# Requests for transposing the quantised rows, moved behind the weight requests of the following matmul

### What is the reference?

```python
x = L0_attn_q
xn = _layernorm(x, axis=-1)
x = x + _L0_attn_ref(xn, W_q, W_k, W_v, W_o) + _L0_ffn_ref(xn, w1, b1, ln_g, ln_b, w2, b2)

def act_quant(x):
    scale = 127.0 / jnp.clip(jnp.max(jnp.abs(x), axis=-1, keepdims=True), 1e-05)
    q = jnp.clip(jnp.round(x * scale), -128.0, 127.0) / scale
def weight_quant(w):
    scale = 1.0 / jnp.clip(jnp.mean(jnp.abs(w)), 1e-05)
    q = jnp.clip(jnp.round(w * scale), -1.0, 1.0) / scale
def bitlinear158(x, w, b):
    xq = act_quant(rms_norm(x))
    wq = weight_quant(w)
    return jnp.einsum('bsd,od->bso', xq, wq) + b
# feed-forward, inner = 8192:
h = jax.nn.silu(bitlinear158(x, w1, b1))
h = jax.nn.gelu(h, approximate=False)
h = layer_norm(h, ln_g, ln_b)
return bitlinear158(h, w2, b2)
```

### What does the change do?

The two halves of the first rounding and their transposes are no longer put together: "ready" comes behind the two roundings, and their transposes are put at the next piece, which is behind the first F step. The further transposes come two pieces or more behind their rounding. For the last two groups, where no F follows, the pieces are spread over the last steps of Y of group 6 and the first of Y of group 7.

```diff
         for g in range(8):
-            fill = self.pass2(g + 1) if g < 7 else iter(())
+            if g < 7:
+                fill = self.pass2(g + 1)
             self.ffn2(g, fill)
             if g < 6:
                 self.ffn1(g + 2, fill)
-            for _ in fill:
-                pass
+                for _ in fill:
+                    pass
+        assert next(fill, "end") == "end"
...
         self.put("scale", g)
         yield "normed"
-        for u in range(2):
-            self.put("quant", g, u)
-            self.put("tq", g, u)
+        self.put("quant", g, 0)
+        self.put("quant", g, 1)
         yield "ready"
+        self.put("tq", g, 0)
+        self.put("tq", g, 1)
         for u in range(2, 8):
             yield
+            if u % 2 == 0:
+                yield
+                yield
             self.put("quant", g, u)
+            if u % 2:
+                self.put("tq", g, u - 1)
             yield
-            self.put("tq", g, u)
-            if g < 7:
+            if u % 2:
                 yield
+                self.put("tq", g, u)
...
                 if k + 4 < 256:
                     self.put("w2", k + 4)
-                if at != "ready" or (g == 6 and 8 * e + rz > 26):
-                    at = next(fill, None)
-                    if g == 6 and at is None:
-                        at = "ready" if 8 * e + rz > 18 else None
+                slot = 8 * e + rz
+                if at != "ready" or (g == 6 and slot > 21) or g == 7:
+                    at = next(fill, "ready") or at
+                if g == 7:
+                    next(fill, None)
+                    next(fill, None)
```

### What does the profiler show before the change?

The page is one execution under the profiler, slowest core; times in us unless marked ns, Lnnn a source line. Parts: engine busy times, 40 slices in busy tenths (PEclk is TensorE's granted clock), DMA queues, the critical chain, the costliest instruction groups (busy, mean ns, idle before and its releaser), DMA issues.

```text
span 4035.9 us, 48723 instructions; the slowest of 8 cores (3994.2 to 4035.9 us)
## 1 busy us (share of the span) xinstructions
PE 3487.5 (86%) x16532; PEld 1598.6 (40%) x16532; DVE 1708.2 (42%) x2335; ACT 1495.0 (37%) x2030; POOL 613.6 (15%) x914
## 2 busy tenths in 40 slices
PE   5989999999789899688849979699697997979969
PEld 2434444444334444233314434244243443434424
DVE  5656735545631002235523633535337354363451
ACT  3334413466545565363224315124061240512400
POOL 1323330023232200000000110111101111011111
PEclk9999999999889999898979989899898998989989
DMA  9999899979899998889879887788788988789675
GB/s 241 260 267 292 268 225 299 307 257 295 282 298 288 279 264 225 261 246 246 234 213 240 237 223 224 224 219 246 192 225 244 233 240 217 219 237 222 199 210 178
DMA packets 444372, 985.96 MB, mean 244 GB/s; under 512 B 198624, under 2 KB 215264, under 8 KB 436960
## 3 DMA queue, kind: packets, MB, share of 16 engines
q1 hardware_dynamic: 322256, 549.99, 46.6%
q0 software_dynamic: 88032, 317.77, 29.5%
q10 hardware_dynamic: 33840, 115.10, 10.0%
HBM read 858.98 MB, written 115.34 MB: 241 GB/s over the span
## 4 chain that ended last, share of the span: by engine, by line
PE 54%; DMA 23%; issue 7%; DVE 7%; ACT 4%; SPq 3%; POOL 1%; DVEq 0%; ACTq 0%; POOLq 0%
PE F L854 19%; PE Y L889 14%; PE KP L710 10%; DMA WS<-w_in 6%; DMA TR<-tr_in 4%; PE Y L755 4%; PE AT L782 3%; PE Y L870 3%; SPq L1559 3%; DMA w2q_scr<-O 2%; DMA W1B<-w1q_scr 1%; PE AT L835 1%; DMA y<-BA 1%; DMA base_scr<-BS 1%; DMA xn_scr<-XN 1%
## 5 line engine op out<-in xcount | busy, mean ns | idle before, releaser
L889 PE MATMUL Y<-W,Q2T 128*128 128x512 fp8e4 x4096 | 904.7, 384 | 204.8 <-DMA W<-w2q_scr 202.8
L854 PE MATMUL F<-W1B,XQF 128*128 128x512 fp8e4 x3584 | 783.9, 382 | 81.8 <-DMA W1B<-w1q_scr 81.8
L710 PE MATMUL KP<-XT,WKQ 128*128 128x512 bf16 x3072 | 684.7, 386 | 17.1 <-DVE RT2a L1065 11.6
L889 PEld LDWEIGHTS Y<-W,Q2T 128*128 128x128 bf16 x4096 | 403.3, 99 | 705.0 <-issue 235.2
L854 PEld LDWEIGHTS F<-W1B,XQF 128*128 128x128 bf16 x3584 | 351.6, 98 | 513.1 <-issue 95.9
L710 PEld LDWEIGHTS KP<-XT,WKQ 128*128 128x128 bf16 x3072 | 302.9, 99 | 388.0 <-issue 41.9
L1095 DVE SCALAR_TENSOR_TENSOR H<-F,DQ,B 128x512 f32<-128x512 f32 x256 | 191.6, 750 | 624.0 <-PE F L854 587.3
L1239 ACT ACTIVATE O<-WS,nmag 128x1024 fp8e4<-128x1024 f32 x256 | 288.1, 1145 | 289.4 <-DVE WS L965 142.6
L1228 ACT ACTIVATE WS<-WS 128x1024 f32<-128x1024 f32 x248 | 261.7, 1056 | 299.6 <-DMA WS<-w_in 228.5
L1286 ACT ACT_TABLE_LOAD x32 | 41.1, 1283 | 823.3 <-DVE H L1095 823.3
L1125 DVE SCALAR_TENSOR_TENSOR H<-H,HS,GB 128x1024 f32<-128x1024 f32 x256 | 311.8, 1281 | 64.9 <-DMA GB<-g_in 62.1
(11 more groups left out here) (112 smaller groups left out, 2778.6 us busy)
## 6 DMA issues: line engine op xcount, KB each, us to landing
W<-w2q_scr SPq DMA_DIRECT2D x256, 512.0 KB, 5.7
W1B<-w1q_scr SPq DMA_DIRECT2D x224, 512.0 KB, 4.5
WS<-w_in POOLq DMA_DIRECT2D x222, 512.0 KB, 10.5
WS<-w_in ACTq DMA_DIRECT2D x172, 512.0 KB, 9.7
WS<-w_in SPq DMA_DIRECT2D x110, 512.0 KB, 9.9
TR<-tr_in SPq DMA_DIRECT2D x96, 512.0 KB, 13.1
XA<-x_in SPq DMA_DIRECT2D x32, 1024.0 KB, 19.0
B<-b_in POOLq DMA_DIRECT2D x128, 256.0 KB, 5.2
```

What stands on the lines that cost most here:

```text
L710: i = pe.matmul(self.KP[n % 3][:, h * 512:(h + 1) * 512], self.WKQ[j][:, d * 256 + h * 128:d * 256 + h * 128 + 128], xt[..., d * 128:(d + ...
L854: m = pe.matmul(self.FP[2 * (n % 2) + i % 2], self.XQF[i % 2][:, dd * 128:(dd + 1) * 128], self.w1buf(k)[:, d * 512:(d + 1) * 512], start= ...
L889: m = pe.matmul(self.YP[n % 4], self.Q2T[g % 2][:, t * INNER + oc * 128:t * INNER + oc * 128 + 128], self.W2[k % 4][:, o * 512:(o + 1) * 5 ...
```

### How long did it take before?

| | |
|---|---|
| median of 3 runs | 4007.26 us (3996.82 to 4018.42) |
| the profiled execution: time, span | 4037.41 us, 4035.9 us |
| PE busy | 3487.5 us, 86% |
| VectorE busy | 1708.2 us, 42% |
| ScalarE busy | 1495.0 us, 37% |
| the 16 DMA engines moved | 985.96 MB, mean 244 GB/s |
| granted TensorE clock, all cores | 0.939 to 0.943 |

### What was predicted before the run?

PE was taken as starved of w2 weights once in each Y phase, behind SyncE's waiting transposes. Terms 174 + 15 + 12 - 24 = 177 us given back led to 3830 us, range 3795 to 3880.

### Faster or slower?

Faster: a run takes 2.9% less time than it did.

The changed kernel takes 3898.9 us (median of 4 runs, 3882.64 to 3901.39) against 4012.84 us (median of 4 runs, 3996.82 to 4022.34) for the kernel before: a ratio of 0.9711, 95% interval 0.9668 to 0.9755, about 114 us less. It is faster, as was forecast, but the time lies 69 us above the predicted 3830 us and outside the range of 3795 to 3880 us.

What follows compares the result with a forecast made beforehand.

Steps and rivals of the forecast that it cites:

- The starved PE in Y: Y phases, groups 0 to 6: w2 requests stand behind SyncE's waiting transpose; six gaps of 29 us go, 174 us.
- The last two groups: Y of groups 6 and 7: about 14 of group 6's 29 us stay, 15 go; no gain counted in group 7.
- VectorE is then not yet the limit: Y phases: VectorE reaches the first rounding about 95 us after Y began; Y's 512 gapless matmuls need about 111 us.
- What F gives back: F, w1 load of step 5: late behind two transposes in SyncE's queue; 4 us more for six groups, 24 us.
- The half-speed restart: PE after each removed gap: the half-speed restart no longer happens, some 2 us each, 12 us gained.
- Contention: F phases: transposes beside full weight traffic hold SyncE and DMA engines; F starves 30 us a group, 4025 us; slower 0.04.

### Why was the prediction partly right, and where it failed?

The main cause of the measured outcome: the change ended 181 us of PE waiting for w2 (202.8 to 22.1 us on the slowest core), and 82.1 us of new waiting in F, for VectorE to drain F's PSUM banks into the tile H, took back nearly half. The first was forecast, the second was not. "The stretch" below is the time from the start of F of group 1 to the end, and a base tile is what a piece of Y is added to before it is stored as y.

- **The starved PE in Y: right.** The prediction said that SyncE, standing at a transpose that waits for VectorE's rounding, withheld the w2 loads, and that this would go in six of seven groups and shrink in the seventh: 189 us in all. With the change those six Y phases run with gaps of 7.4 us on w2 in all, two of them with none (512 matmuls in 110.67 and 110.90 us), and the waits on w2 fell by 180.7 us.
- **The last two groups: right on what stays, partly by luck on what goes.** The prediction kept 14 of 29 us in Y of group 6, at the w2 load of step 27. The trace has one w2 wait of 13.8 us at that step, and 5.8 us for transposed rows early in Y of group 7. But the 29 us were the mean of seven groups; this group had waited 21.10 us before, so some 6 us went there and not 15. The total came near since a w2 wait of 7.8 us in Y of group 7, for which no gain had been counted, went too.
- **"VectorE is then not yet the limit": the step that failed.** The prediction compared when VectorE reaches the first rounding (some 95 us after Y begins) with when Y ends (111 us), and stopped there. Behind the rounding stood the drain of Y's third quarter, a store of y, a base load into the same buffer, an add, the drain of the fourth quarter, and only then F's drain into H, and GpSimd's b1 request stood behind the same stores and loads. In one F phase VectorE drained Y's third quarter at 3266 us, waited 16.09 us for a base load, and reached F's first piece at 3296.89 us, 22 us after F began; the piece that needed the next b1 came at 3321.57 us. F waited 8.55 and 9.27 us for these two. With the b1 loads of the third and fourth pieces requested by ScalarE instead of GpSimd, the waits on H went from 70.0 to 22.4 us in the median core. With four base buffers instead of two in the changed kernel, and their loads requested three Y steps earlier, the waits on H went from 70.0 to 0.0 us in the median core, and the time from 3899 us to 3820 to 3870 us. The predicted 3830 us lies in that span, but this is no proof of the sum, since the same edit also makes the kernel before 0.5% faster.
- **What F gives back: right sign, wrong cause and size.** The prediction gave back 24 us, through w1 loads late behind two transposes in SyncE's queue. The w1 waits fell instead, from 23.7 to 8.0 us on the slowest core, and in the six F phases that were meant from 15.3 to 0.9 us. That is not only because F now waits for H meanwhile: with four base buffers, where F never does on this core, they were 2.8 us in these six phases, with two transposes together all the same. F's waits in all rose from 23.7 to 90.1 us, by 66 us.
- **The half-speed restart: not gained, because of the same step.** The prediction counted 12 us for restarts of TensorE's clock that would no longer happen. The restarts moved: F stops up to twice a phase, and the clock falls again. Of the changed kernel, PE busy and PEclk before the stops, in the first, and just after the second (us, PE, PEld, DVE, ACT, POOL, PEclk, DMA share, GB/s):

```profile
3275.00:3289.00 14.00, 14.00 (x66) 6.24 (x64) 0.69 (x1) 0.00 (x0) 0.54 (x1) 1.00 1.07 176
3289.00:3297.70 8.70, 0.22 (x2) 0.00 (x0) 2.74 (x5) 0.00 (x0) 0.82 (x2) 0.78 1.06 109
...
3322.40:3327.00 4.60, 4.54 (x11) 1.61 (x12) 4.31 (x5) 0.76 (x1) 0.76 (x1) 0.50 0.32 105
```

  The granted clock is 1.00 (2.4 GHz) until the stop and 0.50 (1.2 GHz) right after the second: 11 matmuls in 4.60 us, where the steady stretch has 64 in 13.98. What remains of the stretch once PE's waits are taken off is 1693.5 us before and 1700.6 us after, so 7 us lost instead of 12 gained (8 and, in a second execution, 3 us lost in the median core). With four base buffers, where F no longer stops for H, this rest is 1679 us in the median core against 1692 us before: 13 us gained, the size that was forecast.
- **The sum.** On the slowest core: w2 -180.7, transposed rows +3.8, base tiles +1.6, w1 -15.7, H +82.1, the rest of it +7.1, together -101.8 us from 1922.0 to 1820.2 us.
- **Contention: a part, not the cause.** The prediction's strongest way to a slower kernel had transposes holding SyncE and the DMA engines so long that F starves by 30 us a group. F waited some 14 us a group in the mean (83.0 us in six groups). With each transpose replaced by a plain copy of the same size, which leaves the transposing out, the waits on H were 34.5 us instead of 70.0 us (56.3 us in a second execution). So the transposes lengthen the store and load round trips, and the round trips are there without them. F's first stop follows the time for which the pair of transposes held SyncE's queue: 8.2, 6.2 and 8.6 us beside pairs of 14.9, 12.6 and 15.2 us, and 3.0, 0 and 2.8 us beside pairs of 9.7, 8.6 and 9.4 us; which of the two slows the other is not shown. The Trainium skill says in "DMA: Bandwidth & Descriptors", section "Issuing engines are not separate DMA queues", that DMAs started by ScalarE, SyncE or GpSimd end up on the same 16 DMA engines and interleave. The trace agrees as far as one load can show it: GpSimd's base load of 3280.36 us took 14.4 us to land while SyncE's two transposes were under way, against a median of 6.1 us.
- **Buffers.** The Trainium skill, in "Perfetto Trace Analysis", section "Optimization Strategy", reads the same gap repeating on the engine that should be saturated as a possible sign of too few buffers. The trace agrees: up to two gaps in each of six F phases, 82.1 us in all, and they went with two more buffers of 256 KB and earlier requests.

What stays open: how the DMA engines share out between transposes and loads was not measured by itself. Whether the later places of the other transposes gain anything in time is not settled: with them put back and the first pair left moved, the w1 waits were 15 us more, in two runs of 3908.84 and 3953.05 us. The two extra buffers were not tried without the earlier requests. And the same edit also shortened the kernel before, by 0.5% in time and by 49 us in the stretch in one execution, against some 55 us in time and 86 us in the stretch after the change; so what it gained there is not all the new wait.

### What carries over to other kernels?

When a stall is taken out of the saturated engine, follow each in-order engine from the instant at which it used to be released on to the next thing that the saturated engine needs of it, not just to the one step that the stall was about. Work that hid under the stall, here stores and reloads through two buffers, becomes the next wait. Price it before the change from its own rows. In the kernel before, 23.5 us lay between the drain of Y's third quarter (3370.05 us) and the last add into a base tile (to 3393.6 us), which was ready 4.5 us before PE had the last quarter of Y for it. Y ended 43 us behind the rounding then, and 17 us behind it with the change.

### What was not expected of the hardware?

A transposing DMA costs its neighbours more than a plain DMA of the same 512 KB. With plain copies at the same places PE's waits on H were 34.5 us, against 70.0 and 56.3 us in two executions with transposes. SyncE's queue passed a pair of copies in 1.1 to 2.1 us, where the six pairs of transposes held it for 8.6 to 15.2 us. The execution with transposes moved the same 985.96 MB in 444372 packets, 198624 of them under 512 B; with copies it was 320468 and 66528. That is an estimated 2064 small packets for each of the 64 transposes. One pair of copies:

```profile
3513.67 1.26 SPq L1569 DMA_DIRECT2D Q2T<-QB  x2
```
